# First layer of a hybrid Mamba kernel: which engine forms B x dx, which forms h x C, and where B comes from

## The chip, the cores and the metric

The kernel runs on one core of one Trainium2 chip (trn2). The metric is the device time of one execution in microseconds (us). The core has TensorE (PE, matmuls; PEld its weight loads), VectorE (DVE), ScalarE (ACT), GpSimd (POOL) and SyncE (SP, which here only issues DMAs). They run their own instruction streams and meet through semaphores. TensorE writes into PSUM banks of 128 x 512 float32; POOL reads and writes SBUF only.

## The reference

Four layers run one after another over x of 16 batches x 256 steps x 128: a Mamba block, a mixture of experts, an attention layer, and the experts once more. Each gets the layer-normalised activations and adds to them. Only the Mamba block is touched. Cut to what matters, for one batch (D = 256 channels, N = 16 states, T = 256 steps):

```
h    = rms_norm(layer_norm(x));  x1, g = split(h @ in_W + in_b)
x1   = silu(causal_conv4(x1) + conv_b)
delta, B, C = split(x1 @ dbc_W + dbc_b)             # 16, N, N per step
delta = softplus(delta @ dup_W + dup_b)             # T x D
a[t,d,n] = exp(delta[t,d] * -exp(A_log)[d,n])       # decay
b[t,d,n] = (delta*x1)[t,d] * B[t,n]                 # "B x dx", dx = delta*x1
hs[t] = a[t] * hs[t-1] + b[t]                       # the scan over t
y[t,d] = sum_n hs[t,d,n] * C[t,n]                   # "h x C"
out  = (silu(g) * y) @ out_W + out_b + residual
```

The kernel adds the layer-normalised x and out_b to x as the residual.

## The kernel before

Channels lie on partitions, in DC = 2 halves of 128; the free dimension is time. The 16 states are worked on as 8 pairs (m = 0 to 7). For a pair, each of the tiles `decay`, `h` and `hc` holds 2 states x 2 halves x 256 steps = 1024 elements a partition, and each is a ring of four. Each engine has its own program in `mamba_layer`: a prologue, then a body for each of 16 batches (a loop over two bodies in the middle), then an epilogue. The order inside a body is written out by hand: at pair m, certain steps of the next batch (p is the parity of a batch) or of the one after it are done.

For pair m of a batch: TensorE spreads the rows of B and C of the pair over all partitions into PSUM (`spread`, selecting matmuls with `pick`, L361 for C, L365 for B; two banks each). VectorE forms B x dx for the pair (`inputs`, L602), scans (L644, one instruction over 1024 elements; the first element of each of the four runs has decay 0), and for pairs 0 and 7 multiplies by C out of PSUM (L660). For pairs 1 to 6 (`POOL_PAIRS`) ScalarE copies C to SBUF (`copy_c`, L505) and POOL multiplies h by C in two instructions of 512 elements (L279). ScalarE makes the decays, four exponentials a pair (L499). TensorE adds the products up over the states by an identity matmul into the bank `y_ps` (`add_states`, L380), two pairs later (`LAG`).

The rest of a batch lies between the pairs: VectorE takes statistics (L562, L565) and normalises (L572 into z, L575 into xn); POOL makes the factors of the norm from mean and variance (`norm`, L228 to L234: seven operations on 128 x 2), adds xn and out_b to x (`residual`, L242, L243), takes the low half of B and C (`split_bc`, L250) and forms dx (`make_dx`, L256). TensorE transposes z (L317), projects it (L323, L326), convolves (L333), projects delta, B and C (L339), delta (L346) and the output (L354). ScalarE scales, pads (L460), does the two silus (L468, L471), reads B, C and delta (L477 to L479) and makes softplus (L486 to L488). VectorE ends delta (`make_delta`, L581), gates y (L589) and updates x (L595). The layer's weights and those of later layers are loaded by SyncE at the start (L199).

In the last batch's epilogue ScalarE, POOL and VectorE split the experts' weights into two halves (L553, L300, L301, L671).

L67 is the second half of a wait helper (`take`: wait for a semaphore, then count it down), L60 the wait behind a chained instruction, L90 a wait of the class `Lagged`, which waits for an event some pairs back.

Of the kernel before, what the change touches and what calls it, by code (L numbers as in the profile page):

```python
# [20 lines left out]
FP32 = mybir.dt.float32  # L21
# [76 lines left out]
def mamba_layer(nc, sems, x_sb, mw, loaded, later, ew, ident, half):  # L98
# [4 lines left out]
    with ctx:  # L103
# [11 lines left out]
        pick = sb("pick", [96, 2 * NS, P], FP16)  # L115

# [3 lines left out]
        nrm = sb("nrm", [P, 4, TT])  # L120
        xn = sb("xn", [P, TT, DM])
# [3 lines left out]
        taps = sb("taps", [P, DC, KC, P])  # L125
        xs = sb("xs", [P, DC, T])
# [7 lines left out]
        bc = sb("bc", [96, 2, T], FP16)  # L134

        decay = sb("decay", [P, 4, 2, DC, T])
        h = sb("h", [P, 4, 2, DC, T])
        c_sb = sb("c_sb", [P, 2, 2 * T])
        hc = sb("hc", [P, 4, 2, DC, T])
        yg = sb("yg", [P, DC, T])  # L140

        b_ps = [pb("b_ps0"), pb("b_ps1")]
        c_ps = [pb("c_ps0"), pb("c_ps1")]
        y_ps = pb("y_ps")
        t0, t1, t2 = pb("t0"), pb("t1"), pb("t2")

        raw_ready, upper = sem("raw_ready"), {e: sem("upper_" + e) for e in ("dve", "pool")}
        zeros_made = {e: sem("zeros_made_" + e) for e in ("act", "pe")}
        pick_zeroed = sem("pick_zeroed")
        pick_made, taps_made, z_read, gate_free = sem("pick_made"), sem("taps_made"), sem("z_read"), sem("gate_free")  # L150
        pool_chain, dve_chain, act_chain = sem("pool_chain"), sem("dve_chain"), sem("act_chain")
        stats_ready, norm_ready, xn_ready, res_ready = (sem(n) for n in ("stats_ready", "norm_ready", "xn_ready", "res_ready"))
# [3 lines left out]
        dbc_ready, bcd_ready, bc_hi_ready, bc_ready = (sem(n) for n in ("dbc_ready", "bcd_ready", "bc_hi_ready", "bc_ready"))  # L156
        dup_ready, sp_ready, delta_ready = (sem(n) for n in ("dup_ready", "sp_ready", "delta_ready"))
        t2_free = sem("t2_free")
        b_ready, c_ready, decay_ready = sem("b_ready"), sem("c_ready"), sem("decay_ready")
        core_chain, hc_chain, c_chain = sem("core_chain"), sem("hc_chain"), sem("c_chain")  # L160
        b_free, c_free, decay_free, h_free, c_sb_free = (sem(n) for n in ("b_free", "c_free", "decay_free", "h_free", "c_sb_free"))
        h_ready, c_sb_ready = sem("h_ready"), sem("c_sb_ready")
        hc_dve, hc_pool = sem("hc_dve"), sem("hc_pool")
# [3 lines left out]
        LAG = 2  # L167

        POOL_PAIRS = (1, 2, 3, 4, 5, 6)
        DVE_PAIRS = tuple(m for m in range(PAIRS) if m not in POOL_PAIRS)  # L170

        NORM_AFTER, RES_AFTER = 2, 6

        def c_place(m):
            return POOL_PAIRS.index(m) % 2

# [18 lines left out]
        @block.sync  # L195
        def _(sp_eng):
            sp_eng.wait_ge(loaded["mamba"], 16 * len(mw.NAMES))
            for dst, src, ready in later:
                sp_eng.dma_start(dst, src).then_inc(ready, 16)  # L199
            sp_eng.wait_ge(loaded["experts"], 16 * len(ew.NAMES))  # L200
            sp_eng.sem_inc(raw_ready, 1)

        @block.gpsimd
        def _(pool):
            def zeros():


                c = Chain(pool, pool_chain)
                nc.gpsimd.memset(bc[:], 0.0)
                nc.gpsimd.memset(xpad[:, :, 0:KC - 1], 0.0)  # L210
                c.link(nc.gpsimd.memset(decay[:, :, :, :, 0:1], 0.0))
                c.end()
                for s in zeros_made.values():
                    pool.sem_inc(s, 1)
# [9 lines left out]
            def norm():  # L224

                c = Chain(pool, pool_chain)
                take(pool, stats_ready)
                c.link(nc.gpsimd.tensor_scalar(nrm[:, 1, :], mv[:, :, 1], LN_EPS, 1.0, ALU.add, ALU.mult))  # L228
                c.link(nc.gpsimd.tensor_tensor(nrm[:, 0, :], nrm[:, 1, :], half[:, 0:TT], ALU.pow))
                c.link(nc.gpsimd.tensor_tensor(nrm[:, 1, :], nrm[:, 0, :], nrm[:, 0, :], ALU.mult))  # L230
                c.link(nc.gpsimd.tensor_tensor(nrm[:, 1, :], nrm[:, 1, :], mv[:, :, 1], ALU.mult))
                c.link(nc.gpsimd.tensor_scalar(nrm[:, 1, :], nrm[:, 1, :], RMS_EPS, 1.0, ALU.add, ALU.mult))
                c.link(nc.gpsimd.tensor_tensor(nrm[:, 2, :], nrm[:, 1, :], half[:, 0:TT], ALU.pow))
                nc.gpsimd.tensor_tensor(nrm[:, 3, :], nrm[:, 2, :], nrm[:, 0, :], ALU.mult).then_inc(norm_ready, 1)  # L234
                c.end()

            def residual(b):

                c = Chain(pool, pool_chain)
                take(pool, xn_ready)  # L240
                own = x_sb[:, bass.ds(b * TT, TT), :]
                c.link(nc.gpsimd.tensor_tensor(own, own, xn[:], ALU.add))  # L242
                c.link(nc.gpsimd.tensor_tensor(own, own, out_b[:].rearrange("p (o d) -> p o d", o=1).to_broadcast([P, TT, DM]), ALU.add))  # L243
                c.end()
                pool.sem_inc(res_ready, 1)

            def split_bc(p):
                take(pool, bc_hi_ready)
                c = Chain(pool, pool_chain)
                c.link(nc.gpsimd.tensor_tensor(bc[64:96, p], bcd[64:96], bc_hi[64:96], ALU.subtract))  # L250
                c.end()
                pool.sem_inc(bc_ready, 1)

            def make_dx(p):
                take(pool, delta_made)
                nc.gpsimd.tensor_tensor(dx[:, p], delta[:, p], xs[:], ALU.mult).then_inc(dx_ready, 1)  # L256

            def prologue():
                zeros()
                take(pool, pick_zeroed)  # L260
                pool.wait_ge(loaded["mamba"], 16 * len(mw.NAMES))
                norm()
                residual(0)
                norm()
                make_pick()
                split_bc(0)
                residual(1)
                make_dx(0)

            states, c_copied = Lagged(pool, h_ready, 0, PAIRS, POOL_PAIRS), Lagged(pool, c_sb_ready, 0, PAIRS, POOL_PAIRS)  # L270

            def body(b, p, first=False, ahead=True, last=False):
                for n, m in enumerate(POOL_PAIRS):
                    if m == 6 and not last:
                        make_dx(1 - p)
                    c_copied.wait(m, first)
                    states.wait(m, first)
                    for c in range(DC):
                        ins = nc.gpsimd.tensor_tensor(hc[:, m % 4, :, c], h[:, m % 4, :, c],  # L279
                                                      c_sb[:, c_place(m)].rearrange("p (n t) -> p n t", n=2), ALU.mult)  # L280
                    ins.then_inc(hc_chain, 1)
                    pool.wait_ge(hc_chain, n + 1)
                    pool.sem_inc(hc_pool, 1)  # L283
                    pool.sem_inc(h_free, 1)
                    pool.sem_inc(c_sb_free, 1)  # L285
                    if m == NORM_AFTER and ahead:
                        norm()
                    if m == 4 and not last:
                        split_bc(1 - p)
                    if m == RES_AFTER and ahead:  # L290
                        residual(b + 2)
                states.end(first, last)
                c_copied.end(first, last)
                pool.sem_inc(hc_chain, -len(POOL_PAIRS))
# [1367 lines left out]
```

## Time and profile before

| | |
|---|---|
| time, three runs | 1748.81, 1749.7 (median), 1751.83 us |
| the profiled execution | 1754.0 us, span of its profile 1752.2 us |
| first layer | 0 to 694 us; first scans of batches 0, 1, 14, 15 at 31.5, 72.9, 610.2, 648.1 us |
| busy in the whole span | PE 80%, DVE 80%, ACT 65%, POOL 56% |
| mean granted TensorE clock | 0.848 |

The profile is one execution. An instruction's length in it includes time for which it was issued and could not go on, so a mean that is much longer than the shortest of its kind is a sign to look at single instructions. "Idle before" is time for which the engine had issued nothing, with what released it.

### The profile page before, as it was taken

The numbers are of one execution on the slowest core, as the hardware profiler recorded it, in microseconds if no ns is written. First come the engines' busy times: TensorE is split into PE (matmuls) and PEld (weight loads), VectorE is DVE, ScalarE is ACT, GpSimd is POOL, SyncE is SP. The second block draws the span as 40 slices with busy tenths as digits, with TensorE's granted clock in tenths as the row PEclk, the third lists the DMA queues.
The fourth block names the chain that finished last, engine by engine and source line by source line (L and its number), as shares of the span: only waits on it lengthen the run. The fifth ranks groups of instructions, "written<-read, shape, count | busy, mean of one in ns | idle before, by whom it ended". The sixth has DMA issues, their size and how long they took to land. (4 is left out here: it accounts for less than half of the span.)

```text
span 1752.2 us, 22729 instructions
## 1 busy us (share of the span) xinstructions
PE 1409.5 (80%) x6640; PEld 683.3 (39%) x6640; DVE 1401.9 (80%) x2235; ACT 1140.6 (65%) x1640; POOL 973.6 (56%) x951
## 2 busy tenths in 40 slices
PE   5787877777878875899999848777788747999998
PEld 3344444443434432344444313333333323444443
DVE  6898999998899987678887558888878726788875
ACT  4665656666556663455555429999999974555554
POOL 5777777777777767355555533232322103555555
PEclk8888888888798887899999956777766668999999
DMA  4000000000000000342223100000000003422231
GB/s 154 1 1 0 0 0 0 0 0 0 0 0 0 1 1 0 127 164 98 97 97 142 52 0 1 0 0 0 0 0 0 1 0 124 173 104 108 102 145 67
DMA packets 18055, 77.10 MB, mean 44 GB/s; under 512 B 2753, under 2 KB 8018, under 8 KB 9554
## 3 DMA queue, kind: packets, MB, share of 16 engines
q1 hardware_dynamic: 17282, 76.33, 11.1%
q8 instruction: 23, 0.38, 0.1%
q14 instruction: 30, 0.25, 0.0%
q10 hardware_dynamic: 720, 0.15, 0.0%
HBM read 73.85 MB, written 2.62 MB: 44 GB/s over the span
## 5 line engine op out<-in xcount | busy, mean ns | idle before, releaser
L850 POOL TENSOR_TENSOR e_h_lo<-e_h,e_h_hi 128x512 f16<-128x512 f32 x272 | 315.0, 1158 | 272.8 <-ACT e_h_hi L966 261.8
L279 POOL TENSOR_TENSOR m_hc<-m_h,m_c_sb 128x512 f32<-128x512 f32 x192 | 315.7, 1664 | 127.2 <-DVEq L657 113.7
L380 PE MATMUL m_y_ps<-m_hc,ident 128*128 128x512 f32 x512 | 306.7, 731 | 97.4 <-POOLq L283 96.2
L644 DVE TENSOR_TENSOR_SCAN m_h<-m_decay,m_h 128x1024 f32<-128x1024 f32 x128 | 343.5, 2683 | 12.5 <-DVEq L60 7.5
L1061 DVE TENSOR_TENSOR e_cu<-e_u,e_c_bc 128x512 f32<-128x512 f32 x256 | 176.0, 688 | 107.0 <-PE e_u L890 86.2
L961 ACT ACTIVATE e_g<-e_g 128x512 f32<-128x512 f32 x256 | 149.1, 582 | 159.8 <-PE e_g L890 159.7
L499 ACT ACTIVATE m_decay<-m_delta,mw_a_log 128x255 f32<-128x255 f32 x512 | 215.6, 495 | 9.6 <-ACT m_c_sb L505 7.0
L890 PE MATMUL e_g<-e_x_hi,ew_gate_up 128*128 128x512 f16 x544 | 208.5, 383 | 11.4 <-ACTq L965 11.4
L1466 DVE TENSOR_SCALAR a_d<-a_s 128x512 f32<-128x512 f32 x256 | 170.4, 687 | 55.8 <-PE a_s L1300 36.8
L890 PE MATMUL e_u<-e_x_hi,ew_gate_up 128*128 128x512 f16 x544 | 208.7, 384 | 0.0
L966 ACT ACTIVATE e_h_hi<-e_h 128x512 f16<-128x512 f32 x272 | 169.5, 623 | 59.5 <-DVE e_h L1066 58.7
L897 PE MATMUL e_y<-e_h_hi,ew_down 128*128 128x512 f16 x544 | 206.7, 380 | 1.6 <-POOL e_h_lo L850 1.6
L602 DVE TENSOR_TENSOR m_h<-m_b_ps,m_dx 128x1024 f32<-128x1024 f32 x128 | 153.7, 1201 | 46.9 <-DVEq L67 32.5
L1066 DVE TENSOR_TENSOR e_h<-e_g,e_cu 128x512 f32<-128x512 f32 x256 | 177.0, 691 | 16.0 <-DVE e_cu L1061 1.1
L380 PEld LDWEIGHTS m_y_ps<-m_hc,ident 128*128 128x128 f32 x512 | 105.2, 226 | 198.6 <-POOLq L283 115.5
L505 ACT ACTIVATE m_c_sb<-m_c_ps 128x512 f32<-128x512 f32 x96 | 56.9, 593 | 148.9 <-POOLq L285 106.0
L1300 PE MATMUL a_s<-a_qkT 32*128 32x256 f16 x512 | 104.0, 337 | 55.4 <-DVE a_d L1466 42.1
L1389 ACT ACTIVATE a_d<-a_d 128x2048 f32<-128x2048 f32 (+1 forms) x48 | 115.7, 2470 | 5.7 <-ACTq L67 5.5
L1393 ACT ACTIVATE a_d<-a_d,a_near 128x4096 f32<-128x4096 f32 x32 | 116.9, 3701 | 0.2
L1397 ACT ACTIVATE a_d<-a_d 128x2048 f32<-128x2048 f32 x64 | 116.7, 1894 | 0.0
L890 PE MATMUL e_u<-e_x_lo,ew_gate_up 128*128 128x512 f16 x272 | 104.4, 384 | 0.0
L890 PE MATMUL e_g<-e_x_lo,ew_gate_up 128*128 128x512 f16 x272 | 104.2, 383 | 0.0
(170 smaller groups left out, 2264.7 us busy)
## 6 DMA issues: line engine op xcount, KB each, us to landing
e_c_bc<-mix SPq DMA_DIRECT2D x64, 1024.0 KB, 6.7
ew_gate_up<-w_gate_up SPq DMA_DIRECT2D x1, 2176.0 KB, 13.5
out<-x_sb SPq DMA_DIRECT2D x8, 256.0 KB, 2.3
ew_down<-w_down SPq DMA_DIRECT2D x1, 1088.0 KB, 11.4
mix<-e_cT SPq DMA_DIRECT2D x16, 32.0 KB, 1.6
x_sb<-x SPq DMA_DIRECT2D x1, 256.0 KB, 2.9
mw_in_w<-w_in_w SPq DMA_DIRECT2D x1, 256.0 KB
aw_qkvg_w<-w_qkvg_w SPq DMA_DIRECT2D x1, 256.0 KB, 11.0
```

The costliest lines, as they stand in the source:

```text
L279: ins = nc.gpsimd.tensor_tensor(hc[:, m % 4, :, c], h[:, m % 4, :, c], c_sb[:, c_place(m)].rearrange("p (n t) -> p n t", n=2), ALU.mult)
L380: ins = nc.tensor.matmul(y_ps[:], ident[:], hc[:, m % 4, n].rearrange("p c t -> p (c t)"), start=(m == 0 and n == 0), stop=(m == PAIRS - 1 ...
L499: ins = nc.scalar.activation(decay[:, m % 4, n, c, 1:T], delta[:, p, c, 1:T], ACT.Exp, scale=neg_a[:, c, 2 * m + n:2 * m + n + 1])
L602: nc.vector.tensor_tensor(out, b4, d4, ALU.mult).then_inc(core_chain, 1)
L644: nc.vector.tensor_tensor_scan(flat(h[:, m % 4]), flat(decay[:, m % 4]), flat(h[:, m % 4]), 0.0, ALU.mult, ALU.add).then_inc(core_chain, 1)
L850: nc.gpsimd.tensor_tensor(h_lo[:, k], h[:, k], h_hi[:, k], ALU.subtract).then_inc(h_lo_ready, 1)
L890: ins = nc.tensor.matmul(ps[bank][:], ew.gate_up[r][:, e, side], a[:, p], start=(n == 0), stop=(n == 2))
L897: ins = nc.tensor.matmul(y_ps[:], ew.down[r][:, e], a[:, place(e)], start=(e == 0 and n == 0), stop=(e == NE and n == 2))
L966: nc.scalar.activation(h_hi[:, place(e)], h[:, place(e)], ACT.Copy).then_inc(h_hi_ready, 1)
L1061: nc.vector.tensor_tensor(cu[:, e % 2], u_ps[bank][:], c_bc[:, e], ALU.mult).then_inc(core_chain, 1)
L1066: nc.vector.tensor_tensor(h[:, place(e)], g_ps[bank][:], cu[:, e % 2], ALU.mult).then_inc(h_ready, 1)
L1466: ins = nc.vector.tensor_scalar(d[:, p, h], s_ps[h % 2][:], -2.0, 0.0, ALU.mult, ALU.max)
```

## The change

- B goes through DRAM. When B of a batch is in SBUF as 16 rows, SyncE stores them to a scratch tensor `b_rows` and loads them back into all 128 partitions, four DMAs of four states each, into `b_sb` (two batches deep). The spreads of B on TensorE and their two banks are gone.
- POOL forms all B x dx, 16 instructions of 512 elements a batch, up to `LEAD` = 2 pairs ahead of the scan. It keeps `make_dx` and `norm`; the norm now has eleven operations (its constants come from a tile `konst`), and `residual` and `split_bc` leave POOL.
- VectorE multiplies every pair by C out of PSUM, one pair behind the scan. It takes `split_bc` and loses the normalisation.
- C has one PSUM bank in place of two. TensorE adds a pair's states as soon as VectorE's product is made; h is free from the same moment on.
- ScalarE normalises (z, and x with its residual in place) and reads the gate's half out of PSUM early into `graw`; its copies of C are gone. out_b is added by TensorE with a row of ones.
- The projection, the convolution and the other steps of the next batches stand at other pairs. `decay` is four tiles in SBUF, scanned flat, and `hc` a ring of two.

```diff
+            def spread_b(p, again=True):            # SyncE
+                if again:
+                    take(sp_eng, b_free)
+                take(sp_eng, rows_ready)
+                sp_eng.dma_start(b_rows[p], bcd[0:NS, :]).then_inc(rows_stored, 16)
+                take(sp_eng, rows_stored, 16)
+                for q in range(4):
+                    n = NS // 4
+                    sp_eng.dma_start(b_sb[:, p, q * n:(q + 1) * n].rearrange("p n t -> p (n t)"),
+                                     b_rows[p:p + 1, q * n:(q + 1) * n].rearrange("o n t -> o (n t)").to_broadcast([P, n * T])).then_inc(b_loaded[p][q], 16)
...
             def make_dx(p):                         # POOL
                 take(pool, delta_made)
                 nc.gpsimd.tensor_tensor(dx[:, p], delta[:, p], xs[:], ALU.mult).then_inc(dx_ready, 1)
+                take(pool, dx_ready)
+            def inputs(m, p):
+                if m % 2 == 0:
+                    take(pool, b_loaded[p][m // 2], 16)
+                for c in range(DC):
+                    ins = nc.gpsimd.tensor_tensor(h[:, m % 4, :, c], b_sb[:, p, 2 * m:2 * m + 2], dx[:, p, c:c + 1].to_broadcast([P, 2, T]), ALU.mult)
+                ins.then_inc(inputs_ready, 1)
+            products_read = Lagged(pool, h_free, LEAD, PAIRS)
             def prologue():
                 zeros()
                 pool.wait_ge(loaded["mamba"], 16 * len(mw.NAMES))
                 norm()
+                take(pool, pick_zeroed)
+                make_pick()
+                make_dx(0)
+                inputs(0, 0)
                 norm()
+                inputs(1, 0)
             def body(b, p, first=False, ahead=True, last=False):
+                for m in range(PAIRS):
+                    if m == PAIRS - LEAD and not last:
                         make_dx(1 - p)
+                    if m < PAIRS - LEAD or not last:
+                        products_read.wait(m - LEAD, first)
+                        inputs((m + LEAD) % PAIRS, p if m < PAIRS - LEAD else 1 - p)
+                    if m == 3 and ahead:
                         norm()
...
             def body(b, p, first=False, ahead=True, last=False):     # TensorE
                 for m in range(PAIRS):
+                    products.wait(m, first)
+                    pe.sem_inc(h_free, 1)
+                    if m < PAIRS - 1:
+                        spread_c(m + 1, p)
+                    elif not last:
                         take(pe, bc_ready)
+                        spread_c(0, 1 - p)
+                    if m == 0 and not first:
                         take(pe, yg_ready)
                         if not last:
                             pe.sem_inc(gate_free, 1)
+                    add_states(m)
+                    if m == 0 and not first:
                         project_out()
+                    if m == 1 and not last:
+                        project_dbc()
                     if m == 2 and not last:
                         project_delta()
+                    if m == 4 and ahead:
+                        transpose_z()
+                        project_in()
                     if m == 7 and ahead:
+                        convolve()
...
+            def read_in():                          # ScalarE
+                take(act, g_ready)
+                for c in range(DC):
+                    ins = nc.scalar.activation(graw[:, c], t2[:, c * T:(c + 1) * T], ACT.Identity, bias=in_b[:, DC + c:DC + c + 1])
+                ins.then_inc(t2_free, 1)
                 take(act, x1_ready)
...
             def silus(p, first=False):
                 take(act, conv_ready)
...
+                nc.scalar.activation(gate[:, p]..., graw[:]..., ACT.Silu)
...
                         if m == 4:
                             softplus()
+                    if ahead:
+                        if m == 5:
+                            normalise(b + 2)
+                        if m == 6:
+                            scale_hT()
+                        if m == 7:
+                            read_in()
...
             def body(b, p, first=False, ahead=True, last=False):     # VectorE
                 for m in range(PAIRS):
+                    if m == 2 and not first:
                         gate_y(1 - p)
+                    if m == 2 and ahead:
                         statistics(b + 2)
+                    if m == 3 and not first:
+                        update(b - 1)
+                    if m == 5 and not last:
                         make_delta(1 - p)
+                        split_bc(1 - p)
                     dve.wait_ge(decay_ready, m + 1)
+                    dve.wait_ge(inputs_ready, m + 1)
+                    nc.vector.tensor_tensor_scan(flat, decay[m % 4][:], flat, 0.0, ALU.mult, ALU.add).then_inc(scan_chain, 1)
+                    if m > 0 or not first:
+                        spreads.wait(m - 1, first)
+                        multiply((m - 1) % PAIRS)      # hc = h x C, C out of PSUM
+                    dve.wait_ge(scan_chain, m + 1)
                     dve.sem_inc(decay_free, 1)
```

## Rows read from the trace of the kernel before

**Rows 1.** The page: busy time and share; POOL's busy tenths in 40 slices.
```profile
PE 1409.5 (80%) x6640; PEld 683.3 (39%) x6640; DVE 1401.9 (80%) x2235; ACT 1140.6 (65%) x1640; POOL 973.6 (56%) x951
...
POOL 5777777777777767355555533232322103555555
```

**Rows 2.** Windows from first scan to first scan: stretch, length, busy by engine, clock.
```profile
72.90:113.20 40.30, 32.85 (x102) 17.14 (x103) 37.14 (x30) 25.22 (x53) 30.87 (x23) 0.77 0.00 1
...
154.30:198.20 43.90, 34.96 (x107) 18.84 (x106) 36.91 (x30) 25.56 (x54) 31.56 (x23) 0.78 0.00 0
...
570.00:610.20 40.20, 33.04 (x106) 17.57 (x106) 38.07 (x30) 25.23 (x53) 31.19 (x23) 0.83 0.00 0
610.20:648.10 37.90, 27.82 (x96) 14.29 (x96) 33.34 (x23) 24.87 (x52) 29.20 (x16) 0.86 0.00 1
```

**Rows 3.** Groups of one period, 362.0 to 403.1: count | busy, mean ns | idle before.
```profile
L644 DVE TENSOR_TENSOR_SCAN m_h<-m_decay,m_h 128x1024 f32<-128x1024 f32 x8 | 20.9, 2608 | 0.7 <-DVEq L60 0.5
...
L279 POOL TENSOR_TENSOR m_hc<-m_h,m_c_sb 128x512 f32<-128x512 f32 x12 | 19.1, 1616 | 7.1 <-DVEq L657 6.4 <-POOL m_hc L279 0.4 <-POOLq L60 0.3
...
L602 DVE TENSOR_TENSOR m_h<-m_b_ps,m_dx 128x1024 f32<-128x1024 f32 x8 | 9.6, 1202 | 3.4 <-DVEq L67 3.0 <-PE m_b_ps L365 0.4
```

**Rows 4.** VectorE's timeline, 346 to 351: start, length in us.
```profile
346.11 3.35 DVE L644 TENSOR_TENSOR_SCAN m_h<-m_decay,m_h 128x1024 f32<-128x1024 f32 x1
349.39 1.19 DVE L602 TENSOR_TENSOR m_h<-m_b_ps,m_dx 128x1024 f32<-128x1024 f32 x1
```

**Rows 5.** POOL's timeline, 336 to 360; x2 is two instructions, one behind the other.
```profile
336.75 1.69 POOL L228 TENSOR_SCALAR m_nrm<-m_mv 128x2 f32<-128x2 f32 x1 [0.45 <-POOLq L67]
...
343.12 2.48 POOL L279 TENSOR_TENSOR m_hc<-m_h,m_c_sb 128x512 f32<-128x512 f32 x2
346.00 4.54 POOL L279 TENSOR_TENSOR m_hc<-m_h,m_c_sb 128x512 f32<-128x512 f32 x2 [0.40 <-POOL m_hc L279]
...
356.72 2.78 POOL L256 TENSOR_TENSOR m_dx<-m_delta,m_xs 128x512 f32<-128x512 f32 x1 [0.43 <-POOLq L67]
```

**Rows 6.** POOL's timeline at the start: the norm before any scan.
```profile
7.47 0.19 POOL L228 TENSOR_SCALAR m_nrm<-m_mv 128x2 f32<-128x2 f32 x1 [2.53 <-POOLq L67]
...
9.38 0.70 POOL L233 TENSOR_TENSOR m_nrm<-m_nrm,half 128x2 f32<-128x2 f32 x1
10.16 0.20 POOL L234 TENSOR_TENSOR m_nrm<-m_nrm 128x2 f32<-128x2 f32 x1
```

**Rows 7.** The timeline of the first batch's way to its first scan.
```profile
14.84 0.84 ACT L460 ACTIVATE m_xpad<-m_t,mw_in_b 128x256 f32<-128x256 f32 x2 [2.32 <-ACTq L67]
...
16.53 1.28 ACT L468 ACT_TABLE_LOAD   x1 [0.85 <-ACTq L67]
...
20.02 0.84 ACT L471 ACTIVATE m_xs<-m_t,mw_conv_b 128x256 f32<-128x256 f32 x2 [1.35 <-ACTq L67]
...
27.12 0.69 DVE L581 SCALAR_TENSOR_TENSOR m_delta<-m_t,m_sp 128x512 f32<-128x512 f32 x1 [2.25 <-DVEq L67]
...
31.51 2.29 DVE L644 TENSOR_TENSOR_SCAN m_h<-m_decay,m_h 128x1024 f32<-128x1024 f32 x1
```

**Rows 8.** The timeline of the layer's end.
```profile
687.08 0.69 DVE L589 TENSOR_TENSOR m_yg<-m_y_ps,m_gate 128x512 f32<-128x512 f32 x1 [5.26 <-DVEq L67]
...
694.14 0.41 DVE L595 TENSOR_TENSOR x_sb<-m_t,x_sb 128x256 f32<-128x256 f32 x1
```

**Rows 9.** DMA issues of the expert layers: count, KB each, us to landing.
```profile
e_c_bc<-mix SPq DMA_DIRECT2D x64, 1024.0 KB, 6.7
...
mix<-e_cT SPq DMA_DIRECT2D x16, 32.0 KB, 1.6
```

**Rows 10.** TensorE adding one pair's states, twice; VectorE waiting for TensorE.
```profile
339.14 1.88 PE L380 MATMUL m_y_ps<-m_hc,ident 128*128 128x512 f32 x4
...
345.70 3.78 PE L380 MATMUL m_y_ps<-m_hc,ident 128*128 128x512 f32 x4 [3.08 <-POOLq L283]
...
159.81 1.23 DVE L602 TENSOR_TENSOR m_h<-m_b_ps,m_dx 128x1024 f32<-128x1024 f32 x1 [3.19 <-PE m_b_ps L365]
```

More of the change, by code:

```diff
@@ L199, in _ @@
                 sp_eng.dma_start(dst, src).then_inc(ready, 16)
+            spread_b(0, again=False)
+            spread_b(1, again=False)
+            with sp_eng.Fori(0, NB // 2 - 1):
+                spread_b(0)
+                spread_b(1)
             sp_eng.wait_ge(loaded["experts"], 16 * len(ew.NAMES))
@@ L463, in silus @@
             def silus(p, first=False):
-                take(act, g_ready)
-                if not first:
-                    take(act, gate_free)
-                for c in range(DC):
-                    nc.scalar.activation(gate[:, p, c], t0[:, c * T:(c + 1) * T], ACT.Silu, bias=in_b[:, DC + c:DC + c + 1])
                 take(act, conv_ready)
@@ L472, in silus @@
                 ins.then_inc(xs_ready, 1)
+                if not first:
+                    take(act, gate_free)
+                nc.scalar.activation(gate[:, p].rearrange("p c t -> p (c t)"), graw[:].rearrange("p c t -> p (c t)"), ACT.Silu)
                 nc.scalar.preload_act_table_set("natural_log_exp_and_others")
@@ L620, in prologue @@
                 take(dve, z_read)
-                normalise(1)
+                statistics(1)
                 make_delta(0)
-                take(dve, dx_ready)
+                split_bc(0)
                 dve.wait_ge(loaded["x_rest"], 16)
-                take(dve, b_ready)
-                inputs(0, 0)
             def body(b, p, first=False, ahead=True, last=False):
-                done = 1
                 for m in range(PAIRS):
-                    if m == LAG and not first:
+                    if m == 2 and not first:
@@ L641, in body @@
-                    dve.wait_ge(core_chain, done)
-                    dve.sem_inc(b_free, 1)
+                        split_bc(1 - p)
                     dve.wait_ge(decay_ready, m + 1)
-                    nc.vector.tensor_tensor_scan(flat(h[:, m % 4]), flat(decay[:, m % 4]), flat(h[:, m % 4]), 0.0, ALU.mult, ALU.add).then_inc(core_chain, 1)
-                    done += 1
-                    scanned = done
-                    if m < PAIRS - 1 or not last:
-                        dve.wait_ge(b_ready, m + 1)
-                        states_read.wait(m - 3, first)
-                        if m == PAIRS - 1:
-                            take(dve, dx_ready)
-                        inputs((m + 1) % PAIRS, p if m < PAIRS - 1 else 1 - p)
-                        done += 1
@@ new lines, in body @@
+                    flat = h[:, m % 4].rearrange("p n c t -> p (n c t)")
+                    nc.vector.tensor_tensor_scan(flat, decay[m % 4][:], flat, 0.0, ALU.mult, ALU.add).then_inc(scan_chain, 1)
[3 more added lines that the diff above has]
+                    dve.wait_ge(scan_chain, m + 1)
+                    dve.sem_inc(decay_free, 1)
+                spreads.end(first, last)
+                dve.sem_inc(b_free, 1)
@@ L662, in body @@
+                dve.sem_inc(scan_chain, -PAIRS)
                 dve.sem_inc(decay_ready, -PAIRS)
-                if not last:
-                    dve.sem_inc(b_ready, -PAIRS)
-                    dve.sem_inc(core_chain, 1 - done)
+                dve.sem_inc(inputs_ready, -PAIRS)
             def epilogue():
+                spreads.wait(PAIRS - 1)
+                multiply(PAIRS - 1)
                 gate_y((NB - 1) % 2)
```

265 lines of the change are left out of this document (82 added, 183 removed).

## The prediction

> **What bounds the kernel now.** I read the page's busy line and slices first: VectorE is at 80%, and POOL is busy mainly in the first sixteen slices, which are the first layer [rows 1]. Nothing else is edited, so only that layer, 0 to 694 us, is argued. Then the windows cut at each batch's first scan: 13 periods from 72.9 to 610.2 make 537.3 us, 41.33 each; 11 of them take 40.2 to 42.0 and two about 43.7. VectorE is busy 37 of 41 us, POOL 31, TensorE 32, ScalarE 25 [rows 2]. Busy time says VectorE is the bound. The groups of instructions say something is wrong with that: the scan has a mean of 2608 ns and the POOL product 1616 ns [rows 3], while single ones take 2.29 and 1.24 (two in 2.48) [rows 5, 7].
>
> The timelines of the two engines, side by side, explain it. POOL starts a product at 346.00 and VectorE a scan at 346.11; the scan takes 3.35 and the POOL pair 4.54 [rows 4, 5]. The first POOL product ends at 347.3, the scan at 349.46 (2.15 later), the second product at 350.54 (1.08 later). They ran one after another, though on two engines. A tiny POOL operation on 2 elements that starts at 336.75 under a scan takes 1.69 instead of 0.19, and dx, of a product's size, takes 2.78 [rows 5, 6]. So a scan and a POOL operation exclude each other for their whole length. VectorE's product of a PSUM bank with an SBUF tile takes 1.19 beside a POOL product and is not disturbed (349.39 to 350.58, POOL busy until 350.54). This is the true resource of the layer: POOL's time plus the scans, one after another.
>
> The prices on that chain: a scan inside a pair of POOL products lengthens the pair from 2.48 to 4.54, of which 0.06 is a late start, so 2.0 [rows 5]; a POOL product in a row costs 1.22 (1.24, overlapped a little).
>
> **The change, part by part, for one batch in the middle.**
> POOL: 12 products h x C become 16 products B x dx of the same size, each 512 elements a partition from two SBUF tiles: 16 x 1.22 = 19.5. dx stays: 1.22, and the new wait for its own result is a gap of some 0.3. The residual's two additions (0.73 each) and split_bc (0.67) leave POOL. The norm goes from seven small operations to eleven: the seven took 2.89 from 7.47 to 10.36 with nothing beside them [rows 6]; four more at 0.2, two of them chained with 0.08, make 3.7. The Trainium skill, "GPSIMD Engine Reference", section "4.1 Engine selection", advises VectorE for elementwise work, with GpSimd about twice as slow on two inputs; here two POOL products (2.44) stand against one on VectorE (1.20), so the rule speaks against the move of B x dx. By its factor of two the 16 products would cost 16 x 1.20 = 19.2, by the rows 19.5.
> Scans: 8 x 2.0 = 16.0 in POOL's chain, a little less for those that fall into gaps.
> Sum of the chain: 19.5 + 1.5 + 3.7 + 16.0 = 40.7; VectorE's split_bc, now with two SBUF inputs, adds at most 0.3, and the one scan that falls into the norm's start costs 0.2 less.
>
> VectorE: it loses 8 products B x dx, the four normalisations (3.0 with waiting) and gains 6 products h x C at 1.2. Its own work is 8 scans of 2.2, 8 products of 1.12, gate 0.6, statistics 0.75, update 0.35, delta with its chain 1.2, split 0.3: 30 us. To this comes up to 1.2 wait for the port at each scan, about 9: 39. And one new stall. y's bank, C's single bank and the small projections make this chain: product 1 ends, spread C 0.4, add states 1.9, dbc 1.1, read 0.6, then after product 2 spread, add, project delta (3.1), softplus 2.0. Laid out by hand against pairs of 4.43 (2.0 + 2 x 1.22) it delivers about 25 us after the batch's first inputs, and VectorE asks for it at 23.3: 1.8 us of stall. VectorE's total is then about 41: as long as POOL's. With a lead of at most two pairs between them I lay out POOL, VectorE and TensorE through one batch and get back to the starting state after 40.6. TensorE has clock phases (granted mean 0.77 to 0.86 in the windows [rows 2]): states are added in 1.88 or 3.78, and in the two long periods VectorE waited 3.2 us for a TensorE bank [rows 10]. C now has one bank instead of two, so such lateness stays; I add 0.5 a period, between nothing and the 0.4 mean that it costs now (41.33 against 40.9) plus the same again. New period: 41.2, with bounds 40.0 (below) and 43. Against 41.33 that is -0.1 x 13 = -1.7 us.
>
> ScalarE: loses 6 copies at 0.59, gains 4 normalising activations of 128 elements; between 0.23 (32 elements) and 0.49 (255) each, I take 0.35, so -2.1 a batch on an engine with 15 us idle: nothing; without its cover 2 us a batch. TensorE loses 16 spreads of B, 3.5 us a batch, also off the chain.
>
> SyncE and DMA: per batch a 16 KB store and four loads of 512 KB. The nearest rows are 32 KB to DRAM in 1.6 and 1024 KB in 6.7 [rows 9]: 2 + 4 x 3.4 = 16 us, first quarter some 6 us after B is there, at about 26 in my layout. POOL wants it at 36. Cover: 10 us; if that is gone, its excess counts 15 times.
>
> **Before the first batch** everything is serial, so this costs. The norm is 0.8 longer; ScalarE reads the gate half first, so that the padded x comes at about 18.3 instead of 14.84, and the table load (1.28) that was hidden beside the convolution now stands behind it, as does the gate's silu and the second load before dbc is read. By these steps xs comes 4.3 late (20.02 before) and delta 4.7 late (27.12 before). Then dx, two POOL products (2.5, in place of VectorE's 1.2) and the first scan starts at about 37.3 instead of 31.5 [rows 7]. B's first quarter lands at about 34.7, just as POOL comes to it. POOL then makes the norm of batch 1 before inputs(1), so the second scan waits until 45.3. With the rest of the batch at POOL's pace the second batch's first scan is at 81.4 instead of 72.9: +8.5, between +4 (norm of batch 1 hidden) and +13 (B's load behind the weights).
>
> **The end.** Batch 14 has no norm: 37.2 instead of 37.9 [rows 2]. In the last batch POOL is free after 31 us, its weight splitting starts earlier and one scan waits for it; y is gated at about 39.5 after the first scan instead of 39.0 (687.08 less 648.1), and the last update, behind a weight split that no longer meets a POOL one of 4.3, comes at 44.8 instead of 46.0 (694.14) [rows 8]. That is -0.7 and -1.2, together -1.9.
>
> Sum: 8.5 - 1.7 - 0.7 - 1.2 = +5. The profiled execution took 1754.0 (span 1752.2, 1.8 around it), 4.3 above the median of 1749.7; 1759 against it is **1755** against the median, +0.3%. A measurement of this kernel can tell about 0.2%, 3.5 us.
>
> **Rivals.**
> 1. *The two engines' chains are both full and hand over badly* (25%). With C in one bank and VectorE at 39 to 41, every late TensorE step (clock at half, the wait for z in the middle of a batch) lets POOL run into its lead of two and stop. Two stops of 0.9 a batch give 43.0: 13 x 1.7 = +22, with the start +6.6: 1778. For it: the 3.2 us waits of [rows 10]. Against it: TensorE has 3.5 less to do and no longer waits for POOL.
> 2. *Small POOL operations do not hold the port* (15%, the other sign). If a scan runs beside the norm's two 0.70 powers and in the chain's gaps, 1.2 us a batch fall away; with no TensorE lateness that is 39.9 to 40.0: 13 x -1.35 = -17.5, and +6.6: 1739. It decides once the period is under 40.5. Against it: the tiny operation that lasted until the scan's end; for it: nothing shows a power under a scan. The Trainium skill, "SBUF — State Buffer", section "Who interferes with whom", says that a VectorE instruction with two SBUF inputs and a GpSimd instruction that reads SBUF take one port as an exclusive lock, held for the whole instruction; that speaks against this rival, and by it alone the period would be the 40.6 of the layout. The products and scans of this trace behave so.
> 3. *The exclusion plays no part in the new order* (2%): VectorE alone would give about 31 a batch, 15 x -10: 1600. The mean durations of [rows 3] speak against it.
> 4. *B comes late* (8%): if a load takes twice the nearest row's time and queues, POOL waits 2 to 5 us a batch; 3 x 14 = +42: 1797.
> The forecast has 50%, own range 1746 to 1764.
>
> **How the numbers follow.** Faster: rival 3, most of rival 2 (0.13) and the low part of the forecast (0.08), 0.23. Within 0.2%: 0.16 of the forecast and 0.02 of rival 2, 0.18. Slower: 0.26 of the forecast, rivals 1 and 4: 0.59. The range 1738 to 1785 leaves out rival 3, a part of rival 2 (0.05), the top of rival 1 (0.05) and most of rival 4 (0.06).
>
> **What would show it.** In the changed kernel's profile POOL is busy without idle time in the middle of a batch, its products have a mean near 2.0 (two per 4.43) instead of 1.6; nearly every scan takes 3.2 to 3.4; the normed period is near 41.2; VectorE waits for softplus before delta, 1 to 2 us. POOL's idle before B x dx would be from VectorE and TensorE under rival 1, from DMA under rival 4. First scan at 37, that of batch 1 at 81. The prediction fails if scans stay at 2.3, or if POOL idles over 1 us a batch.

## The result and the profile after

The changed kernel takes 1767.91 us (median of four, 1765.36 to 1771.52) against 1749.26 us (median of four): a ratio of the means of 1.0115, 95% interval 1.008 to 1.015. It is slower by about 1.1%. The profiled executions are 14.9 us apart in their spans (1752.2 and 1767.1), the medians 18.6, because the profiled execution of before was one of its longer ones. 1755 was forecast, with 1746 to 1764 as the forecast's own range and 1738 to 1785 as the range over the rivals: the measured time lies outside the first and inside the second.

The page after, the rows that answer to [rows 1], and the groups whose prices were forecast:

```profile
PE 1378.1 (78%) x6448; PEld 659.5 (37%) x6448; DVE 1342.8 (76%) x2159; ACT 1114.9 (63%) x1624; POOL 1102.2 (62%) x1035
...
POOL 4899999999999988355655533323322103555555
...
L262 POOL TENSOR_TENSOR m_h<-m_b_sb,m_dx 128x512 f32<-128x512 f32 x256 | 518.4, 2059 | 15.6 <-POOLq L67 15.1
...
L602 DVE TENSOR_TENSOR_SCAN m_h<-m_decay,m_h 128x1024 f32<-128x1024 f32 x128 | 356.5, 2785 | 19.2 <-ACT m_decay L479 12.5
```

VectorE is less busy, POOL is at nine tenths in most slices of the first layer. A POOL product has a mean of 2059 ns and the 256 of them waited 15.6 us in all. That is the saturated POOL of the forecast. The windows of a middle batch and of batch 14 (columns as in [rows 2]):

```profile
334.80:375.80 41.00, 29.00 (x96) 15.61 (x94) 33.88 (x26) 23.58 (x53) 40.00 (x29) 0.88 0.14 52
...
621.40:659.80 38.40, 27.84 (x86) 14.19 (x84) 31.74 (x21) 24.72 (x55) 32.74 (x17) 0.87 0.15 55
```

POOL is busy 40.0 of 41.0 us. The first scans of batches 0, 1, 14 and 15 now start at 39.3, 89.1, 621.4 and 659.8, and the layer ends at 708.8. From these the 14.2 us that the layer grew, stretch by stretch:

| stretch | before | after | difference | forecast |
|---|---|---|---|---|
| to the first scan | 31.5 | 39.3 | +7.8 | +5.8 |
| first scan to that of batch 1 | 41.4 | 49.8 | +8.4 | +2.7 |
| 13 periods | 537.3 (41.33 each) | 532.3 (40.94 each) | -5.0 | -1.7 |
| batch 14 | 37.9 | 38.4 | +0.5 | -0.7 |
| batch 15 and the end | 46.5 | 49.0 | +2.5 | -1.2 |

These are two single executions. The repeated body is faster; the change loses in what happens once. The loss in the first batch is in two timelines, VectorE's and ScalarE's:

```profile
39.27 2.29 DVE L602 TENSOR_TENSOR_SCAN m_h<-m_decay,m_h 128x1024 f32<-128x1024 f32 x1 [2.62 <-POOL m_h L262]
54.03 2.29 DVE L602 TENSOR_TENSOR_SCAN m_h<-m_decay,m_h 128x1024 f32<-128x1024 f32 x1 [12.46 <-ACT m_decay L479]
```

```profile
50.85 0.84 ACT L439 ACTIVATE m_graw<-m_t,mw_in_b 128x256 f32<-128x256 f32 x2 [3.67 <-ACTq L67]
51.58 0.84 ACT L443 ACTIVATE m_xpad<-m_t,mw_in_b 128x256 f32<-128x256 f32 x2
52.29 4.88 ACT L479 ACTIVATE m_decay<-m_delta,mw_a_log 128x255 f32<-128x255 f32 x12
```

The second scan waits 12.46 us, for decays, not for POOL. ScalarE's queue in the prologue holds the whole of batch 1's normalisation and projection ahead of them, and that waits in turn for POOL's norm.

The middle of a batch, on VectorE, POOL and TensorE:

```profile
360.54 0.69 DVE L544 SCALAR_TENSOR_TENSOR m_delta<-m_t,m_sp 128x512 f32<-128x512 f32 x1 [3.83 <-DVEq L67]
361.77 1.34 DVE L552 TENSOR_TENSOR m_bc<-m_bcd,m_bc_hi 32x256 f16<-32x256 f32 x1 [0.54 <-DVEq L67]
363.14 3.24 DVE L602 TENSOR_TENSOR_SCAN m_h<-m_decay,m_h 128x1024 f32<-128x1024 f32 x1
...
374.62 1.22 DVE L568 TENSOR_TENSOR m_hc<-m_h,m_c_ps 128x1024 f32<-128x1024 f32 x1 [1.60 <-PE m_c_ps L353]
```

```profile
329.68 23.68 POOL L262 TENSOR_TENSOR m_h<-m_b_sb,m_dx 128x512 f32<-128x512 f32 x11
353.32 2.27 POOL L239 TENSOR_TENSOR m_nrm<-m_mv,m_konst 128x2 f32<-128x2 f32 x1
```

```profile
353.55 0.38 PE L353 MATMUL m_c_ps<-m_bc,m_pick 96*128 96x256 f16 x2 [2.19 <-DVE m_hc L568]
353.76 3.37 PE L358 MATMUL m_y_ps<-m_hc,ident 128*128 128x512 f32 x4
357.06 1.29 PE L338 MATMUL m_t<-m_bcd,mw_dup_w 17*128 17x256 f32 x4
```

POOL runs eleven products without idle time, 2.15 each with the scans between them. VectorE waits 3.83 us for softplus before delta; part of that is TensorE, which adds a pair's states (3.37, at a mean granted clock of 0.55; 1.88 at 348.6) before it projects delta. And VectorE waits 1.60 for C's one bank.

The end of the layer, VectorE, TensorE and POOL, beside [rows 8]:

```profile
690.93 2.01 POOL L293 TENSOR_SCALAR ew_down<-ew_down 128x2176 f32<-128x2176 f32 x1
690.95 4.12 DVE L602 TENSOR_TENSOR_SCAN m_h<-m_decay,m_h 128x1024 f32<-128x1024 f32 x1
...
696.71 6.32 PE L358 MATMUL m_y_ps<-m_hc,ident 128*128 128x512 f32 x8
...
703.17 0.69 DVE L556 TENSOR_TENSOR m_yg<-m_y_ps,m_gate 128x512 f32<-128x512 f32 x1 [5.00 <-DVEq L67]
...
708.38 0.42 DVE L562 TENSOR_TENSOR x_sb<-m_t,x_sb 128x256 f32<-128x256 f32 x1
```

The last scan takes 4.12, since POOL's first weight operation began 0.02 us ahead of it, and the last eight matmuls take 6.32, at a mean granted clock of 0.50 up to 699.0 and of 0.60 after it.

Two of these pieces differ between executions though nothing about them is edited. The first convolution and the last eight matmuls, here and in the first experiment below:

```profile
19.60 5.33 PE L325 MATMUL m_t<-m_xpad,m_taps 128*128 128x256 f32 x16 [1.84 <-PEq L67]
```

```profile
19.48 3.69 PE L325 MATMUL m_t<-m_xpad,m_taps 128*128 128x256 f32 x16 [1.84 <-PEq L67]
...
688.29 3.60 PE L358 MATMUL m_y_ps<-m_hc,ident 128*128 128x512 f32 x8
```

Over the changed kernel and its ten edits the first convolution takes 3.69 or 3.70 in six profiles, where the first scan starts between 37.3 and 38.0, and 5.2 to 6.6 in the other five, where it starts between 39.2 and 41.3. The granted clock reads 1.00 during it in the slow and the fast one shown, so the cause stays open. Some 1.6 us of the +7.8 and 2.7 of the +2.5 in the table are thus chance of this execution.

### The profile page after: what moved, and what is told of

It reads as the page before. It is cut to its first block and busy times, and to the rows that moved or that the text cites. A ratio compares the mean times of both kernels' runs of the same rounds, so it can differ in the third digit from the quotient of the medians.

```text
span 1767.1 us, 21527 instructions
## 1 busy us (share of the span) xinstructions
PE 1378.1 (78%) x6448; PEld 659.5 (37%) x6448; DVE 1342.8 (76%) x2159; ACT 1114.9 (63%) x1624; POOL 1102.2 (62%) x1035
## 5 line engine op out<-in xcount | busy, mean ns | idle before, releaser
L262 POOL TENSOR_TENSOR m_h<-m_b_sb,m_dx 128x512 f32<-128x512 f32 x256 | 518.4, 2059 | 15.6 <-POOLq L67 15.1
L602 DVE TENSOR_TENSOR_SCAN m_h<-m_decay,m_h 128x1024 f32<-128x1024 f32 x128 | 356.5, 2785 | 19.2 <-ACT m_decay L479 12.5
L358 PE MATMUL m_y_ps<-m_hc,ident 128*128 128x512 f32 x512 | 295.0, 707 | 0.5 <-PEq L67 0.5
L353 PE MATMUL m_c_ps<-m_bc,m_pick 96*128 96x256 f16 x256 | 54.2, 296 | 176.9 <-DVE m_hc L568 141.4
L568 DVE TENSOR_TENSOR m_hc<-m_h,m_c_ps 128x1024 f32<-128x1024 f32 x128 | 152.7, 1193 | 20.7 <-PE m_c_ps L353 20.7
L1249 PE MATMUL a_s<-a_qkT 32*128 32x256 f16 x512 | 106.0, 339 | 49.8 <-DVE a_d L1415 39.5
L353 PEld LDWEIGHTS m_c_ps<-m_bc,m_pick 96*128 96x128 f16 x256 | 19.2, 99 | 240.3 <-issue 233.7
L1257 PE MATMUL a_av<-a_d,a_v 128*32 128x256 f32 x1024 | 90.9, 488 | 20.5 <-ACT a_d L1346 20.5
```

Of the source, the lines that this page charges most:

```text
L262: ins = nc.gpsimd.tensor_tensor(h[:, m % 4, :, c], b_sb[:, p, 2 * m:2 * m + 2], dx[:, p, c:c + 1].to_broadcast([P, 2, T]), ALU.mult)
L358: ins = nc.tensor.matmul(y_ps[:], ident[:], hc[:, m % 2, n].rearrange("p c t -> p (c t)"), start=(m == 0 and n == 0), stop=(m == PAIRS - 1 ...
L568: nc.vector.tensor_tensor(hc[:, m % 2], h[:, m % 4], c4, ALU.mult).then_inc(hc_ready, 1)
L602: nc.vector.tensor_tensor_scan(flat, decay[m % 4][:], flat, 0.0, ALU.mult, ALU.add).then_inc(scan_chain, 1)
```

## The experiments

Theory A: POOL's products, with the scans that shut POOL out, set the period, and ScalarE's queue costs half of the start. The rival: the hand-over through TensorE and C's bank, or VectorE's own row, sets it. All kernels are edits of the changed one. Times are medians; ratios are of means, to the kernel before as it ran beside them (medians 1750.03 for the first four edits, 1752.02 for the next four, 1746.88 for the last two), so between these groups the ratios compare better than the times. Periods (the mean of the 13 from the first scan of batch 1) and first lengths (first scan to the first scan of batch 1) are of one profiled execution each.

**Decays of pair 1 first.**

```diff
                 decays(0, 0)
+                decays(1, 0)
                 normalise(1)
...
-                    elif m < PAIRS - 1:
+                    elif m < PAIRS - 1 and not (first and m == 0):
                         decays(m + 1, p)
```

> The changed kernel with one thing moved: ScalarE makes the decays of pair 1 of the first batch before it waits for the norm of batch 1, not after it. Theory A (the start costs 16 us, and half of that is VectorE's second scan standing behind ScalarE's queue until 54.0): the second scan starts at about 47.3, when POOL has its inputs, everything behind it moves up by 6 to 7 us, and the time is about 1761. Rival (TensorE's and ScalarE's work for batch 1 sets the first batch's length anyway): the second scan is early, the first scan of batch 1 stays at 89, 1767 to 1768.

1761.27 us (ratio 1.0058, 1.004 to 1.0076), 6.6 below the changed kernel. The second scan starts at 45.59, now behind POOL:

```profile
45.59 3.26 DVE L603 TENSOR_TENSOR_SCAN m_h<-m_decay,m_h 128x1024 f32<-128x1024 f32 x1 [5.76 <-POOL m_h L262]
```

Batch 1 begins at 83.35 instead of 89.1. But the first scan is 1.7 earlier too, at 37.54, because of the faster convolution shown above. The first length, from there on, falls from 49.8 to 45.8. So the order on ScalarE is worth 4.0 us in these profiles, less than the 6 to 7 of theory A, and the 6.6 between the medians can't be put down to it alone. VectorE still waits 2.02 and 1.01 us for decays in this batch.

**Two of four decay buffers in PSUM, and one.** With an operand in PSUM a scan reads one tensor from SBUF.

```diff
-        decay = [sb(f"decay{i}", [P, 2 * DC * T]) for i in range(4)]
+        decay = [pb(f"decay{i}", width=2 * DC * T) if i in (0, 2) else sb(f"decay{i}", [P, 2 * DC * T]) for i in range(4)]
```

> The changed kernel with two of the four decay buffers (pairs 0, 2, 4, 6) in PSUM, so that these four scans of a batch read only one tensor from SBUF. Theory A (POOL's chain plus the scans that shut it out sets the period): four scans of 2.0 us leave the chain, 41 - 8 = 33; VectorE's own work with its wait for softplus is then the longest, 35 to 37 a batch; 14 to 15 periods shorter by 4 to 6 us, 1680 to 1710. POOL's mean product falls from 2.06 to about 1.6. Rival (the single bank of C and the hand-over through TensorE set the period, the lock is hidden in it): 1760 to 1770. Rival 2 (a scan reads PSUM more slowly, 2.6 us or more): gain under 3 a batch, 1725 or more.

> As the one before, with one decay buffer in PSUM (pairs 0 and 4). Theory A: two scans leave POOL's chain, 41 - 4 = 37 a batch, 15 x 4 = 60 less: about 1708, or up to 1720 where VectorE's waits take over. Rival (hand-over): 1760 to 1770.

Two: 1703.94 us (0.9727, 0.970 to 0.9755), period 37.65. One: 1739.85 (0.9933, 0.9909 to 0.9956), period 39.93. The groups between 130 and 550 us, with two:

```profile
L262 POOL TENSOR_TENSOR m_h<-m_b_sb,m_dx 128x512 f32<-128x512 f32 x179 | 243.2, 1386 | 98.2 <-POOLq L67 62.4 <-POOLq L95 27.9 <-PEq L382 7.5
L602 DVE TENSOR_TENSOR_SCAN m_h<-m_decay,m_h 128x1024 f32<-128x1024 f32 x90 | 216.6, 2407 | 0.3
```

and with one:

```profile
L262 POOL TENSOR_TENSOR m_h<-m_b_sb,m_dx 128x512 f32<-128x512 f32 x169 | 289.5, 1742 | 49.6 <-POOLq L67 42.9 <-PEq L382 6.3
```

POOL's mean product falls from 2071 (same stretch of the changed kernel) to 1742 and 1386, so the exclusion does what was said, and more than the 1.6 expected with two. Two buffers came out inside the forecast of 1680 to 1710; one missed its 1708 to 1720 and lies between theory and rival. POOL now idles, 50 and 98 us in about ten and eleven batches, and the period gives back only 1.0 and 3.3 of the 4 and 8 that POOL was spared. Theory A alone is not enough: something else is as long.

**One POOL product less.** It leaves out the second half of B x dx for pair 3; a memset keeps that half defined.

```diff
-                for c in range(DC):
+                for c in range(1 if m == 3 else DC):
                     ins = nc.gpsimd.tensor_tensor(h[:, m % 4, :, c], b_sb...
```

> The changed kernel without the second of POOL's two products for pair 3 (that half of h isn't formed; POOL does 15 products a batch instead of 16; nothing else changes, VectorE and TensorE do all their work). Theory A (POOL is the bound): 1.2 us less in each of 15 periods, 18 us, 1750. Rival (VectorE with its waits is as long, or the hand-over is the bound): under 5 us less, 1763 or more.

1761.93 us (1.006, 1.0038 to 1.0082), 6.0 below the changed kernel and not 18; the rival's 1763 is closer. In the profiles 2.7 of the difference lies in the last eight matmuls (3.60 against 6.32), which aren't edited. The 13 middle periods are unchanged, 40.90 against 40.94. POOL's view between 130 and 550:

```profile
L262 POOL TENSOR_TENSOR m_h<-m_b_sb,m_dx 128x512 f32<-128x512 f32 x156 | 297.5, 1940 | 38.1 <-POOLq L67 37.7
```

It idles 38.1 where the changed kernel has 3.6, while its products take 297.5 instead of 338.1: nearly all that was left out became idle time. From this came theory B: two rows of work are equally long, POOL's with the scans, and VectorE's own, in which it waits for softplus.

**Projections ahead of the additions on TensorE**, alone and with the product left out.

```diff
+                    if m == 0 and not first:
+                        project_out()
+                    if m == 1 and not last:
+                        project_dbc()
+                    if m == 2 and not last:
+                        project_delta()
                     add_states(m)
-                    if m == 0 and not first:
-                        project_out()
...
```

> The changed kernel with TensorE's three projections (output at pair 0, B and C at pair 1, delta at pair 2) ahead of the addition of that pair's states instead of behind it. Theory B (since leaving out a POOL product gave only a third of what it cost: two chains are equally long, POOL's products with the scans, and VectorE's own row, in which it waits 3.8 us a batch for softplus): the stall before delta falls from 3.8 to under 2 us, but POOL has no idle time to give, so the period stays at 40 to 41: 0 to 8 us less than the changed kernel, 1760 to 1768. Rival (the wait for softplus alone sets the period): 2 us or more off each of 14 periods, 1740 or less.

> Both at once: TensorE's projections first, and POOL without its second product for pair 3 (that half of h isn't formed). Theory B: now both chains are shorter, so the product's 1.2 us a batch comes out in full on top of the other run: 15 to 20 us below the run with the projections first alone. Rival (the two edits act each for itself, as the product alone gave 6 us): 6 us below it.

Alone: 1758.72 us (1.0043, 1.0026 to 1.006), 9 below the changed kernel and just outside the 1760 to 1768 expected, period 40.68. Both: 1744.81 us (0.9957, 0.9941 to 0.9973), 13.9 below that, period 39.68. VectorE's waits between 130 and 550, first in the changed kernel:

```profile
DVE m_delta L544 <- DVEq L67: 32.1, 10, 4.3
DVE m_hc L568 <- PE m_c_ps L353: 13.5, 9, 1.9
DVE x_sb L562 <- DVEq L67: 12.5, 8, 2.8
```

then with the projections first:

```profile
DVE m_h L602 <- POOL m_h L262: 38.6, 20, 3.2
DVE m_bc L552 <- DVEq L67: 5.4, 10, 0.5
DVE m_delta L544 <- DVEq L67: 5.1, 10, 0.9
```

The wait for softplus falls from 32.1 to 5.1 us, and the time comes back as a wait for POOL, 38.6, with little off the period (0.26). Now POOL alone is the bound, and the same left-out product gives 1.0 us a batch where it gave 0.04. Theory B holds: 0.04 and 0.26 each alone, 1.26 together, a period; by the medians 6.0 and 9.2 alone and 23.1 together. The 13.9 us are somewhat under the 15 forecast.

**All decays in PSUM, as a ring of two**, with the projections first.

```diff
-        decay = [sb(...) for i in range(4)]
+        decay = [pb(f"decay{i}", width=2 * DC * T) for i in range(2)]
...
-            scanned = Lagged(act, decay_free, 3, PAIRS)
+            scanned = Lagged(act, decay_free, 1, PAIRS)
```

> All decays in PSUM, as a ring of two in place of four, and the projections first. No scan reads two tensors from SBUF. Theory: POOL's chain is its own 25 us, VectorE's about 31 with nothing to wait for at the port; scans take 2.3 all of them, POOL's products 1.27. What is left is that ScalarE may now run only one pair ahead: it stalls VectorE at its table loads, 1 to 3 us a batch. Period 33 to 36, 1640 to 1690. Rival (the ring of two costs more than the lock gives): 38 or more a batch, 1710 or more.

1656.77 us, ratio 0.9452 (0.9418 to 0.9486), period 34.14: time and period are inside what was expected, but the stall behind ScalarE that was named for it did not come (scans waited 0.4 us in all). Between 130 and 550:

```profile
L262 POOL TENSOR_TENSOR m_h<-m_b_sb,m_dx 128x512 f32<-128x512 f32 x198 | 248.8, 1281 | 115.5 <-POOLq L67 76.1 <-POOLq L95 28.6 <-PEq L382 10.4
L602 DVE TENSOR_TENSOR_SCAN m_h<-m_decay,m_h 128x1024 f32<-128x1024 f32 x98 | 223.8, 2284 | 0.4
...
L568 DVE TENSOR_TENSOR m_hc<-m_h,m_c_ps 128x1024 f32<-128x1024 f32 x98 | 117.4, 1198 | 29.4 <-PE m_c_ps L353 29.4
```

Both engines run side by side at their undisturbed lengths, 1281 and 2284 ns, and the scan is no slower for reading PSUM. From the first scan of batch 1 to that of batch 14, with the projections first and all decays in SBUF, then with all in PSUM (columns as in [rows 2]):

```profile
85.53:614.40 528.87, 386.09 (x1224) 204.56 (x1223) 459.81 (x313) 307.01 (x679) 516.42 (x365) 0.91 0.15 52
```

```profile
85.38:529.20 443.82, 365.83 (x1224) 203.86 (x1222) 384.20 (x313) 306.79 (x677) 316.50 (x364) 0.91 0.18 62
```

POOL's busy time falls from 39.7 to 24.3 a batch for the same instructions, 1.9 for each of the eight scans. The largest wait of VectorE that is left is for C's bank, 29.4 us in twelve batches; no run shortens it alone.

**Putting parts together.** Two buffers in PSUM, projections first, and the start mended (decays of pair 1 first, POOL's norm of batch 1 before the first dx); then the same start on the ring of two (a wait of ScalarE for the first scan ahead of batch 1's silus keeps xs safe):

```diff
+                norm()
                 make_dx(0)
                 inputs(0, 0)
-                norm()
                 inputs(1, 0)
```

> The parts that helped together: decays of pairs 0, 2, 4, 6 in PSUM and the others in SBUF (ring of four), projections first, at the start the decays of pair 1 before ScalarE's work for batch 1, and POOL's norm of batch 1 before the first dx, where POOL is idle. Theory B: the run with two PSUM buffers (1704) less 10 to 12 at the start and 1 to 2 in each of 13 periods: 1670 to 1682. Rival (that run's period of 37.6 is set by the port, not by softplus): 1692.

> The run with all decays in PSUM (1657) with the start put right: the decays of pair 1 before ScalarE's work for batch 1, and POOL's norm of batch 1 before the first dx. The first length (first scan to the first scan of batch 1) fell from 48.1 to 36.5 where this was done with two PSUM buffers; here it should fall from 46.2 to about 34: 1645. Rival (the ring of two lets ScalarE run only one pair ahead, so its work for batch 1 stands in the way of the decays of pair 2 anyway): 5 us or less, 1652 or more.

1690.86 us (0.9653) with two buffers: the rival's 1692. The first length fell to 36.5, but the period is 37.06 instead of 37.65; VectorE waits 34.6 us in eleven batches for C's bank. The number is the rival's; its reason, the port, isn't shown, since VectorE's longest wait is for that bank and neither was changed by itself. With the ring of two 1651.12 us (0.9447, 0.9419 to 0.9474), 5.7 below the run without the mended start; the first length is 38.8 instead of 46.2, between theory and rival. This is the lowest median of the study, but each beside its own kernel before the two ring kernels have 0.9447 and 0.9452, which the intervals don't tell apart; the 7.4 us of the first length are what the profiles show.

**The input projection cut in two.**

```diff
                     if m == 4 and ahead:
                         transpose_z()
+                    if m == 5 and ahead:
                         project_in()
+                    if m == 6 and ahead:
+                        project_gate()
```

> The same, and TensorE's input projection of the batch after next cut in two: the x half at pair 5, the gate half at pair 6, in place of both at pair 4, where 4 us of it (at half clock) stand in front of the spread of C for pair 6 and VectorE waits 2.8 us for that bank. Theory (with the port out of the way the single bank of C is the next bound): the wait of 2.4 a batch falls under 1, period from 34.1 to about 32.8: 17 to 20 us below the other run. Rival (the wait only moves to the next pairs or to softplus): within 5 us of it.

1699.38 us (0.9725), 48 above the run that it was to improve: both theories missed. VectorE and ScalarE show where it went:

```profile
381.05 2.29 DVE L612 TENSOR_TENSOR_SCAN m_h<-m_decay,m_h 128x1024 f32<-128x1024 f32 x1 [3.92 <-ACT m_decay L486]
```

```profile
377.90 0.84 ACT L446 ACTIVATE m_graw<-m_t,mw_in_b 128x256 f32<-128x256 f32 x2 [4.20 <-ACTq L67]
378.63 0.84 ACT L450 ACTIVATE m_xpad<-m_t,mw_in_b 128x256 f32<-128x256 f32 x2
379.34 3.26 ACT L486 ACTIVATE m_decay<-m_delta,mw_a_log 128x255 f32<-128x255 f32 x8
```

ScalarE stands 4.20 us in front of the late gate half, and the decays of the next batch stand behind it. With two buffers no decays are in store and VectorE waits 3.92 us. That four buffers would cover the wait was not tried. That is 3.5 a period (37.60 against 34.13). It has the form of the changed kernel's prologue, now in every batch.

## Why the prediction was right or wrong

The direction and the main mechanism held; the size was short, +5 against +14.9 on the profiled spans. The time fell inside the wide range, above the top of the forecast's own (1764) and below rival 1 (1778). Of the layer's +14.2 against +4.9, the start is 7.7 worse than forecast, batch 14 and the end 4.9 worse, the periods 3.3 better: misses of both signs, which partly cancelled.

*The exclusion and POOL's chain: right.* POOL's products were forecast near 2.0 and have 2.06; POOL without idle time, right. "Nearly every scan takes 3.2 to 3.4" is wrong: the mean is 2.79, 54 of the 128 take over 3.1 and 54 under 2.4. Part of that hangs on the wait for softplus: with the projections first 77 take over 3.1 (mean 2.98). What decides it for the others isn't shown. The chain was laid out at 40.6; where POOL really is the only bound, with the projections first, the period is 40.68. That a scan costs POOL 2.0 is borne out by its removal: 1.9 for each scan, products of 1281 ns, period 34.1. The Trainium skill, "SBUF — State Buffer", section "Who interferes with whom", says that a VectorE instruction with at most one SBUF input, outside the 2-port performance modes, does not contend with GpSimd. By that section the trace agrees (1281 and 2284 ns side by side).

*VectorE's row as long as POOL's: right, and its stall mis-sized.* 1.8 us before delta was forecast; the batch shown has 3.8 and ten batches 3.2 in the mean (32.1 in all). In the batch shown the addition before project_delta took 3.37 at a granted clock of 0.55, not 1.9. That the two rows together bind was only a remark in the layout, and the experiments show it to be the fact on which every edit turns: each alone is worth little.

*The allowance for TensorE, 0.5 a period: mis-sized.* 40.6 and 0.5 make 41.1, not the 41.2 that was carried on, and 40.94 was measured; the term that I put at -1.7 is -5.0. Rival 1 (43) did not come.

*"POOL then makes the norm of batch 1 before inputs(1), so the second scan waits until 45.3": this is the step that failed.* POOL kept that date (the inputs were ready by 47.2), but the scan started at 54.0, because I costed ScalarE's order at nothing and never listed what stands in its queue ahead of decays(1). The start was forecast at +8.5 and is +16.2, 7.7 more. Of these, 5.7 lie in the first length (49.8, not 44.1). With these decays first it is 45.8, so 4.0 of them are this step; there the second scan starts at 45.59, where the forecast had it, and waits of 2.02 and 1.01 for later decays remain. The other 2.0 lie before the first scan (39.3, not 37.3), where the convolution took 5.33 instead of the 3.68 of before. That is not an error of the sum: in the six profiles in which the same convolution takes 3.69 or 3.70, the first scan starts at 37.3 to 38.0. With the norm moved too, and two decay buffers in PSUM, the first length is 36.5.

*The end, -1.9: +3.0 in this execution, and not settled.* The last eight matmuls take 6.32 at a granted clock of 0.50 to 0.60 (3.70 before), and one scan waited for POOL's weight operation as forecast. The same eight take 3.60 in the profile with these decays first and in the one with a product less. In the first of these batch 14 and the end take 36.5 and 46.1, 1.8 less than before; in the other 38.5 and 46.3, 0.4 more. So most of the +3.0 goes with the clock that this execution was granted, and neither the forecast nor its opposite is shown.

*Rival 2, half right, and without weight.* A power that starts under a scan is shut out; with the projections first, POOL and VectorE:

```profile
191.47 2.68 POOL L246 TENSOR_TENSOR m_nrm<-m_nrm,half 128x2 f32<-128x2 f32 x1
```

```profile
191.37 2.29 DVE L602 TENSOR_TENSOR_SCAN m_h<-m_decay,m_h 128x1024 f32<-128x1024 f32 x1
```

But a scan that starts 0.05 us after a power, at 310.57 in the run with a product less, takes 2.28, while the power runs from 310.52 to 311.22. The first form stands ten times in the middle of the one run, the second six times in the other (starts 0.04 to 0.27 apart).

*Rival 4: right to price low.* B's quarters took 5.4 us from issue to landing; in the middle of a batch the first lands 7 to 10 us before POOL reads it (loads issued at 353.9, landing 3.8 to 6.9 us later, first product of the next batch at 367.8). *ScalarE and the spreads at nothing* holds in the middle of a batch; at the start ScalarE's order, at 4.0, is the largest single miss.

## What to carry to other kernels

Two engines that exclude each other for the length of an instruction have one budget: add their instructions up, and ask of each whether an operand can lie where it needs no shared port. Here that took the kernel with the projections first from 1758.72 to 1656.77 us, 5.8%, where moving the work from one engine to the other cost 1.1%. Whether the kernel before would have gained as much was not tried. When work is moved between queues, write down for each queue what stands ahead of the first thing that the next engine waits for, in the prologue as well as in the body. And if leaving out work on a fully busy engine gains next to nothing, another row is as long; shorten both before judging either.

## What was not expected of the hardware

- The exclusion is not the same both ways for a tiny operation: a 128 x 2 power under a scan lasts 2.68 instead of 0.70, a scan that starts just after such a power has its usual 2.28.
- A scan of 1024 elements whose decays come from PSUM takes 2284 ns, the undisturbed length with all in SBUF ([rows 7], 2.29).
- ScalarE's exponentials of 255 elements take 465 ns a piece in the run with all decays in PSUM, and 500 where they go to SBUF, as this group of the changed kernel has it:

```profile
L479 ACT ACTIVATE m_decay<-m_delta,mw_a_log 128x255 f32<-128x255 f32 x332 | 138.4, 500 | 0.4
```
